# Splitting a fused pass over x into a statistics pass and a projection pass

### What is the reference?

```python
xn = layernorm(x)                       # x: 4 x 4096 x 2048, eps 1e-5
# branch 1: linear recurrence, 256 complex states per sequence
Bu_re, Bu_im = xn @ gB_re.T, xn @ gB_im.T
H_t = A * H_(t-1) + Bu_t                # complex, along the tokens
s = H_re @ C_re.T - H_im @ C_im.T + D * xn
# branch 2: a block with a router
routed = sigmoid(xn @ w_router + b_router) > 0.5
h = xn + (rmsnorm(xn) @ wv + bv) @ wo
mlp = (silu(h2 @ w_gate) * (h2 @ w_up)) @ w_down     # h2 = rmsnorm(h), 5632 wide
out = x + s * silu(where(routed, h + mlp, xn))
```

### What was edited?

Each fused pass becomes two passes over x. The order in P0 is now: statistics of xT in tiles of 128x2048 (1 MB), its rows, its four broadcasts; statistics of xNB, its rows and broadcasts; the B pass of xNB in tiles of 128x1024, its rotation and scan; the B pass of xT. The cast to bf16 is done by VectorE. xT's rotation and scan are emitted after phase 3 of the first half. In phase 5 the first gate load is issued ahead of the wait for h2.

```diff
+    def stats_pass(src, own):
+        for k in range(NK):
+            sl = k % 2
+            if k >= 2:
+                wait("sync", sV, mkv[k - 2])
+                wait("sync", sT, mkt[k - 2])
+            mk_x = dma("sync", sX[sl], xb[sl], src[k * 128:(k + 1) * 128, :])
+            wait("vector", sX[sl], mk_x)
+            mkv[k] = cp("vector", xbf[sl], xb[sl], inc=sV)
+            wait("scalar", sV, mkv[k])
+            mk_sq = act(xsq[sl], xbf[sl], AF.Square, inc=sS)
+            if own:
+                wait("tensor", sX[sl], mk_x)
+                for q in range(4):
+                    mm(ps[q][0:2, :], sw_sb[:, 2 * k:2 * k + 2],
+                       xb[sl][:, q * 512:(q + 1) * 512], k == 0, k == NK - 1)
+            else:
+                wait("tensor", sV, mkv[k])
+                for q in range(4):
+                    mm(ps[q][0:1, :], ones_bf[:, :],
+                       xbf[sl][:, q * 512:(q + 1) * 512], k == 0, k == NK - 1)
+            wait("tensor", sS, mk_sq)
+            for q in range(4):
+                mkt[k] = mm(ps[4 + q][0:1, :], ones_bf[:, :],
+                            xsq[sl][:, q * 512:(q + 1) * 512], k == 0, k == NK - 1,
+                            inc=sT if q == 3 else None)
...
+    def bu_pass(src, mbc, rbc, mk_ps_free):
+        wait("sync", sG, sG.v)
+        wait("sync", sV, sV.v)
+        wait("tensor", sV, mk_ps_free)
+        for qp in range(2):
+            c0 = qp * TS
...
+            if qp == 1:
+                wait("sync", sV, sV.v)
             for k in range(NK):
                 sl = k % 2
...
+                mk_x = dma("sync", sX[sl], xbh[sl],
+                           src[k * 128:(k + 1) * 128, c0:c0 + TS])
+                wait("vector", sX[sl], mk_x)
+                if k >= 2:
+                    wait("vector", sT, mkt[k - 2])
+                mkg_cast[k] = cp("vector", xbf_s[sl], xbh[sl], inc=sV)
+                wait("tensor", sV, mkg_cast[k])
                 for pl in range(4):
...
+                    for q in range(2):
+                        mkt[k] = mm(ps[pl * 2 + q][:, :],
...
+            mk_free = milestone("vector")
+            wait("tensor", sV, mk_free)
+            for di in range(4):
+                stt("vector", upl[di][:, c0:c0 + TS], mbc[:, c0:c0 + TS],
+                    smc(C_BS + di), upl[di][:, c0:c0 + TS], AL.mult, AL.add)
+                tt("vector", upl[di][:, c0:c0 + TS], upl[di][:, c0:c0 + TS],
+                   rbc[:, c0:c0 + TS], AL.mult)
...
+    nb_free, nb_fv = bu_pass(xNB.ap(), mnb_bc, rnb_bc, mk_ps0)
+    rotate_scan(None)
...
-    fused_pass(xT.ap(), True)
+    ow_free, ow_fv = bu_pass(xT.ap(), m_bc, r_bc, nb_free)
+
+    def lru_tail_own():
+        rotate_scan([smc(C_GI + i) for i in range(4)])
+        for i in range(4):
+            cp("vector", g_bf[:, i * T:(i + 1) * T], upl[i])
+        milestone("vector")
...
+            mk_wg = dma("gpsimd", sWv[slw],
+                        wring[slw].rearrange("p (k c) -> p k c", k=NK),
+                        gate_p[j].rearrange("k p c -> p k c"))
             if j < 2:
                 wait("gpsimd", sV, mk_h2tt)
                 wait("gpsimd", sS, mk_h2[0])
-            mk_wg = dma("gpsimd", sWv[slw],
-                        wring[slw].rearrange("p (k c) -> p k c", k=NK),
-                        gate_p[j].rearrange("k p c -> p k c"))
...
         mk_v_last = phase3(s)
+        if s == 0:
+            lru_tail_own()
```

More of the change, by code:

```diff
@@ L306, in build_nc @@
     milestone("vector")
+    xb = [arF(64 + 8 * i, T) for i in range(2)]
+    xbf = [arB(80 + 4 * i, T) for i in range(2)]
+    xsq = [arB(88 + 4 * i, T) for i in range(2)]
     row2 = arF(32, T)
+    row_S1 = arF(40, T)
     row_sx2 = arF(48, T)
     row_tmp = arF(56, T)
[L311 to L322, removed]
-    onescol = arF(140, 1)
+    def stats_pass(src, own):
+        mkv = {}
+        mkt = {}
+        for k in range(NK):
[23 more added lines that the diff above has]
+                            inc=sT if q == 3 else None)
+        return mkt[NK - 1]
@@ new lines, in build_nc, with bcast @@
+    ps_rd = {}
+    def bcast(row_ap, dst, qn=4):
+        mk_ev = None
+        for q in range(qn):
+            bank = 6 + (q % 2)
+            wait("tensor", sV, ps_rd.get(bank, 0))
+            mk1 = mm(ps[bank][:, :], ones1[:, :], row_ap[:, q * 512:(q + 1) * 512],
+                     True, True, inc=sT)
+            wait("vector", sT, mk1)
+            mk_ev = cp("vector", dst[:, q * 512:(q + 1) * 512], ps[bank][:, :],
+                       inc=sV)
+            ps_rd[bank] = mk_ev
+        return mk_ev
@@ new lines, in build_nc @@
+    pmark("P0stats_own")
+    wait("tensor", sSm, mk_small)
+    mk_os = stats_pass(xT.ap(), True)
+    wait("vector", sT, mk_os)
+    for q in range(4):
+        cp("vector", row2[0:2, q * 512:(q + 1) * 512], ps[q][0:2, :])
+    for q in range(4):
+        cp("vector", row_sx2[0:1, q * 512:(q + 1) * 512], ps[4 + q][0:1, :])
+    mk_ev = milestone("vector")
+    wait("sync", sV, mk_ev)
+    mk_s1 = dma("sync", sH[0], row_S1[0:1, :], row2[1:2, :])
+    rowm = row2[0:1, :]
+    tsc("vector", rowm, rowm, INV_D, AL.mult)
@@ new lines, in build_nc @@
+    mk_m = milestone("vector")
+    wait("scalar", sV, mk_m)
+    mk_m2 = act(row_tmp[0:1, :], rowm, AF.Square, inc=sS)
+    wait("vector", sS, mk_m2)
+    stt("vector", row_sx2[0:1, :], row_sx2[0:1, :], INV_D, row_tmp[0:1, :],
+        AL.mult, AL.subtract)
+    tsc("vector", row_tmp[0:1, :], row_sx2[0:1, :], 1e-5, AL.add)
+    mk_v = milestone("vector")
+    wait("scalar", sV, mk_v)
+    mk_sq = act(row_tmp[0:1, :], row_tmp[0:1, :], AF.Sqrt, inc=sS)
+    wait("vector", sS, mk_sq)
+    op("vector", lambda E: E.reciprocal(row_tmp[0:1, :], row_tmp[0:1, :]))
@@ new lines, in build_nc @@
+    mk_r = milestone("vector")
+    wait("tensor", sV, mk_m)
+    bcast(rowm, m_bc)
+    wait("tensor", sV, mk_r)
+    bcast(row_tmp[0:1, :], r_bc)
+    tsc("vector", rowm, row_sx2[0:1, :], 1e-5, AL.add)
+    op("vector", lambda E: E.reciprocal(rowm, rowm))
+    tt("vector", rowm, row_sx2[0:1, :], rowm, AL.mult)
+    tsc("vector", rowm, rowm, 1e-6, AL.add)
+    mk_v = milestone("vector")
+    wait("scalar", sV, mk_v)
+    mk_sq = act(rowm, rowm, AF.Sqrt, inc=sS)
+    wait("vector", sS, mk_sq)
+    op("vector", lambda E: E.reciprocal(rowm, rowm))
@@ new lines, in build_nc @@
+    tt("vector", rowm, rowm, row_tmp[0:1, :], AL.mult)
+    mk_rr = milestone("vector")
+    wait("tensor", sV, mk_rr)
+    bcast(rowm, rr1_bc)
+    onescol = arF(140, 1)
+    op("vector", lambda E: E.memset(onescol, 1.0))
+    mk_oc = milestone("vector")
+    wait("tensor", sV, mk_oc)
+    mk_S2 = None
+    for k in range(NK):
+        mk_S2 = mm(ps[5][0:1, 0:1], sw_sb[:, 2 * k + 1:2 * k + 2], onescol,
+                   k == 0, k == NK - 1, inc=sT if k == NK - 1 else None)
+    wait("vector", sT, mk_S2)
@@ new lines, in build_nc @@
+    cp("vector", small[0:1, C_T1:C_T1 + 1], ps[5][0:1, 0:1])
+    wait("vector", sH[0], mk_s1)
+    tsc("vector", row_tmp[0:1, :], m_bc[0:1, :], small[0:1, C_T1:C_T1 + 1],
+        AL.mult)
+    tt("vector", row_tmp[0:1, :], row_S1[0:1, :], row_tmp[0:1, :], AL.subtract)
+    tt("vector", row_tmp[0:1, :], row_tmp[0:1, :], r_bc[0:1, :], AL.mult)
+    tsc("vector", row_tmp[0:1, :], row_tmp[0:1, :], br_sb[0:1, 0:1], AL.add)
+    tsc("vector", row_tmp[0:1, :], row_tmp[0:1, :], 0.0, AL.is_gt)
+    mk_msk = milestone("vector")
@@ new lines, in build_nc @@
+    wait("tensor", sV, mk_msk)
+    bcast(row_tmp[0:1, :], mask_bc)
+    pmark("P0stats_nb")
+    fence(("tensor",))
+    mk_ns = stats_pass(xNB.ap(), False)
+    wait("vector", sT, mk_ns)
+    for q in range(4):
+        cp("vector", row2[0:1, q * 512:(q + 1) * 512], ps[q][0:1, :])
+    for q in range(4):
+        cp("vector", row_sx2[0:1, q * 512:(q + 1) * 512], ps[4 + q][0:1, :])
+    tsc("vector", rowm, rowm, INV_D, AL.mult)
+    mk_m = milestone("vector")
+    wait("scalar", sV, mk_m)
+    mk_m2 = act(row_tmp[0:1, :], rowm, AF.Square, inc=sS)
@@ L324, in build_nc @@
+    wait("vector", sS, mk_m2)
+    stt("vector", row_sx2[0:1, :], row_sx2[0:1, :], INV_D, row_tmp[0:1, :],
+        AL.mult, AL.subtract)
+    tsc("vector", row_sx2[0:1, :], row_sx2[0:1, :], 1e-5, AL.add)
+    mk_v = milestone("vector")
+    wait("scalar", sV, mk_v)
+    mk_sq = act(row_sx2[0:1, :], row_sx2[0:1, :], AF.Sqrt, inc=sS)
+    wait("vector", sS, mk_sq)
+    op("vector", lambda E: E.reciprocal(row_sx2[0:1, :], row_sx2[0:1, :]))
+    mk_rnb = milestone("vector")
     mnb_bc = arF(120, T)
@@ L325, in build_nc @@
     rnb_bc = arF(128, T)
[L326 to L402, removed]
@@ new lines, in build_nc @@
+    wait("tensor", sV, mk_m)
+    bcast(rowm, mnb_bc)
+    wait("tensor", sV, mk_rnb)
+    bcast(row_sx2[0:1, :], rnb_bc)
+    wait("tensor", sBc, mk_bcat)
+    fence(("tensor",))
+    mk_bs = None
+    for pl in range(4):
+        for k in range(NK):
+            mk_bs = mm(ps[3][:, pl:pl + 1],
```

(145 more changed lines are left out.)

### What does the profiler show before the change?

The page is one execution under the profiler, slowest core; times in us unless marked ns, Lnnn a source line. Parts: engine busy times, 40 slices in busy tenths (PEclk is TensorE's granted clock), DMA queues, the critical chain, the costliest instruction groups (busy, mean ns, idle before and its releaser), DMA issues.

```text
span 3723.3 us, 32929 instructions; the slowest of 8 cores (3702.1 to 3723.3 us)
## 1 busy us (share of the span) xinstructions
PE 2840.0 (76%) x11755; PEld 1157.9 (31%) x11992; DVE 1100.7 (30%) x1608; ACT 514.2 (14%) x746; POOL 362.9 (10%) x311
## 2 busy tenths in 40 slices
PE   4483844418885999999588782977599999968887
PEld 0110100103332444444233330433244444423333
DVE  5355144450252010100334435025201010144344
ACT  3341322122112000000000002111200000000000
POOL 0000000001111111111001000110111111111010
PEclk8796866759997999999798895998799999988998
DMA  3230211136767887786776873776877887678776
GB/s 74 46 86 24 69 29 29 31 90 68 102 102 136 79 79 72 77 79 68 101 111 100 116 109 107 69 100 102 138 75 73 79 79 73 63 115 115 113 100 101
DMA packets 740370, 314.69 MB, mean 85 GB/s; under 512 B 683890, under 2 KB 685938, under 8 KB 740210
## 3 DMA queue, kind: packets, MB, share of 16 engines
q0 software_dynamic: 679728, 178.28, 48.9%
q1 hardware_dynamic: 60482, 134.30, 12.5%
HBM read 457.23 MB, written 33.55 MB: 132 GB/s over the span
## 4 chain that ended last, share of the span: by engine, by line
PE 61%; DMA 16%; DVE 12%; issue 5%; ACT 3%; PEld 1%; PEldq 1%; DVEq 1%; ACTq 0%; POOL 0%; SPq 0%; POOLq 0%
PE ps L150 61%; DMA arena<-down_p 9%; DVE arena L154 5%; ACT arena L171 2%; DMA arena<-wv_p 2%; DMA arena<-wo_p 1%; DMA arena<-xNB 1%; PEld ps L150 1%; DVE arena L158 1%; DMA arena<-up_p 1%; DMA arena<-xT 1%; PEldq L184 1%; DVE arena L387 1%; DVEq L118 1%; DVE arena L473 1%
## 5 line engine op out<-in xcount | busy, mean ns | idle before, releaser
L150 PE MATMUL ps<-arena 128*128 128x512 bf16 x11027 | 2549.9, 389 | 498.1 <-DMA arena<-down_p 192.0
L150 PEld LDWEIGHTS ps<-arena 128*128 128x128 bf16 x11264 | 1106.3, 100 | 1948.0 <-issue 723.1
L154 DVE TENSOR_TENSOR arena<-arena,ps 128x512 bf16<-128x512 f32 (+1 forms) x304 | 208.9, 687 | 1274.3 <-ACT arena L171 1122.9
L171 ACT ACTIVATE arena<-arena 128x512 bf16<-128x512 f32 (+4 forms) x374 | 249.9, 668 | 1526.9 <-DVE arena L178 893.7
L154 DVE TENSOR_TENSOR arena<-arena,m_bc 128x512 f32<-128x512 f32 (+1 forms) x128 | 122.7, 958 | 793.3 <-PE ps L150 473.6
L150 PE MATMUL ps<-arena,sw_sb 128*1 128x512 f32 (+1 forms) x416 | 201.9, 598 | 100.5 <-DVE arena L174 54.3
L171 ACT ACTIVATE arena<-ps 128x512 f32<-128x512 f32 x200 | 119.4, 597 | 1109.8 <-PE ps L150 1095.7
L144 POOL DMA_DIRECT2D arena<-gate_p x88 | 100.6, 1144 | 1126.6 <-PE ps L150 993.9
L154 DVE TENSOR_TENSOR arena<-arena 128x512 f32<-128x512 f32 (+8 forms) x260 | 188.3, 724 | 35.0 <-DMA hspill<-arena 12.8
L150 PE MATMUL ps<-arena,ones 1*128 1x512 f32 x56 | 50.9, 1013 | 183.5 <-DVE m_bc L174 96.3
L144 POOL DMA_DIRECT2D arena<-down_p x64 | 85.9, 1343 | 780.6 <-PE ps L150 780.6
(11 more groups left out here) (58 smaller groups left out, 484.6 us busy)
## 6 DMA issues: line engine op xcount, KB each, us to landing
arena<-gate_p POOLq DMA_DIRECT2D x88, 512.0 KB, 6.6
arena<-up_p POOLq DMA_DIRECT2D x88, 512.0 KB, 8.4
arena<-down_p POOLq DMA_DIRECT2D x64, 704.0 KB, 9.4
arena<-xT SPq DMA_DIRECT2D x128, 256.0 KB, 3.7
arena<-xT SPq DMA_DIRECT2D x64, 512.0 KB, 5.4
arena<-xNB SPq DMA_DIRECT2D x64, 256.0 KB, 3.2
arena<-wv_p POOLq DMA_DIRECT2D x32, 512.0 KB, 6.6
arena<-wo_p POOLq DMA_DIRECT2D x32, 512.0 KB, 6.9
```

The source lines that it names most:

```text
L150: E.matmul(o, l, r, start=a, stop=b), inc=inc)
L154: E.tensor_tensor(o, a, b, al), inc=inc)
L171: E.activation(o, i, f, bias=b, scale=s), inc=inc)
```

### How fast was the old version?

| | |
|---|---|
| time, median of 2 runs | 3775.84 us (3730.56 to 3821.11) |
| profiled execution, its own time | 3724.83 us |
| its span on the slowest core | 3723.3 us |
| TensorE matmul busy | 2840.0 us (76%) |
| VectorE busy | 1100.7 us (30%) |
| ScalarE busy | 514.2 us (14%) |
| mean granted TensorE clock, all cores | 0.875 to 0.880 |
| chain that ended last | TensorE 61%, DMA 16%, VectorE 12%, issue 5% |

### Did it help?

The kernel now needs 1.0% less time.

| | before | after |
|---|---|---|
| time, median | 3734.49 us (10 runs) | 3686.92 us (11 runs) |
| ratio after / before | | 0.9897, 95% interval 0.9876 to 0.9919 |
| profiled span, slowest core | 3723.3 us | 3694.0 us |
| HBM read | 457.23 MB | 490.79 MB |
| first wv_p load of phase 3, mean of 8 cores | 774.7 us | 738.6 us |

The kernel became 1.0% faster, some 38 us. The slowest core is core 2 before and core 1 after, so stages are compared on means over the cores or on one and the same core where that matters.

What follows compares the result with a forecast made beforehand. Before the first large matmul stage, waits between engines, not any engine, were taken as the bound. Saving 32 us in P0 and 10 in phase 5, with perhaps 10 given back, led to 3695 us, from 3725 less 30; range 3625 to 3800.

Steps and rivals of the forecast that it cites:

- The sum for P0: All work before phase 3, from the end of the tables: 637 us against 669, so 32 saved although x is read twice.
- the own rows: Row work of the own half before phase 3: reciprocals 40 us, four broadcasts 34, other row work and evictions 41; 115 together.
- the neighbour's rows: Row work and broadcasts of the neighbour's half, before phase 3: 54 us.
- the two B passes: Before phase 3, each loads x again in 32 tiles of about 2.7 us, with evictions and LayerNorm correction: 126 us, twice 252.
- The statistics passes: Statistics of both halves before phase 3: 88 us for the own half, 80 for the neighbour's.
- the rotation: The neighbour's rotation and scan before phase 3, with scans of four times 1.27 us: 48 us.
- the own statistics: First pass after the tables: 16 tiles of 1 MB, two buffers, 5.5 us each, TensorE's 4.3 us beneath: 88 us.
- The 669 us: The two fused passes of the kernel before, from the tables' end at 111.7 us to phase 3's first load at 780.3.
- The work moved under phase 3: Own rotation and scan, 52 us, moved out of P0 under phase 3's matmuls, where VectorE is idle.
- The half-clock risk: Statistics and B passes starved: TensorE at half clock, 1 MB tiles 8 us; adds 80 and 50 us, time about 3830.
- the gate prefetch: Phase 5: gate weights fetched before the wait for h2 take 5 of TensorE's 12.2 us wait off per half, 10 together.
- The 10 us kept back for drains and semaphore hops: Unpriced drains and semaphore hops of the new order, which may give back 10 us of the saving.

### Why was the prediction right?

The main cause of the gain is one moved piece of work. The rotation, scan and cast of the own half left P0, the part before phase 3, and run on VectorE under the matmuls of phase 3 (wv). With this work put back before phase 3 the split kernel took 3738.1 us, a ratio of 1.0023 (0.9984 to 1.0062) to the kernel before: the gain of 1.0% is gone. Splitting the fused pass gained nothing by itself. The prediction said as much ("although x is read twice: the own rotation and scan (52 us) moves under phase 3's matmuls"), and the time, 3686.9 us against 3695 predicted, lies inside its range.

- The sum for P0. Predicted were 637 us in place of 669; on core 1 it is 633 us from the end of the tables to phase 3 (631 us by stages, 88 + 104 + 83 + 42 + 131 + 47 + 136, counted from 115 us on), and over the eight cores phase 3 begins 36 us earlier, against 32 forecast. The terms missed singly and cancelled out, which is luck: the own rows took 104 us against 115, the neighbour's rows 42 against 54, the two B passes 131 and 136 against 126 each. The statistics passes (88 and 83 against 88 and 80) and the rotation (47 against 48) were met. In the own rows, the 34 us for four broadcasts are 3 more than 16 pairs of 0.975 us matmuls give; in the split kernel a matmul of this kind took 1.07 us, which does give 34. A reciprocal of 2048 took 12.94 us, while four of 512 take 4 x 3.34 = 13.4, as priced.
- The price of the own statistics was right, its picture only half. The sum has loads of 5.5 us back to back with TensorE's 4.3 us beneath. In the chain of core 1 the two take turns, a load of 5.0 to 6.5 us, then mostly 4.5 us of matmuls, then the next load, about 10.5 us for each two tiles: with two buffers a load waits for the matmuls of the tile whose buffer it fills. So TensorE's time is not hidden there, it is nearly half of the pace.
- What stood under the tables was left out. The 669 us were called the time of the two fused passes, but the kernel before had done the first of the eight quarters under the tables, between 24 and 69 us (38 us of matmuls before 115 us, against 6 us in the split kernel, whose casts stand behind the tables on VectorE). The forecast was not harmed, since both sums count from the end of the tables.
- The work moved under phase 3 costs nothing there. VectorE's busy time in that stage rose from 39.2 to 89.6 us and the stage took 187 us on average before and after. The move was priced at 52 us; putting it back delayed phase 3 by 45 us on average.
- The half-clock risk did not come. The prediction's strongest way to end slower was TensorE at half clock and 1 MB tiles of 8 us; the tiles landed in 5.0 to 5.5 us, and the granted clock was 0.92 in the own statistics, 0.67 in the neighbour's and 0.80 in the B passes. What the 0.67 in the neighbour's statistics cost was not measured; TensorE was busy for 50 of the 83 us, and the stage took 3 us more than predicted.
- The step that failed is the gate prefetch: the first gate load of phase 5, issued ahead of the wait for h2, was to take 5 of the 12.2 us off that TensorE waits there for its weights, in each half, 10 in all. It is worth nothing that the trace shows. GpSimd's first gate load was never held by the wait that it was moved ahead of. The fence at the head of phase 5 makes GpSimd wait for every DMA semaphore, and the spill of h into hspill lands last, after h2 is done. On every core and in both halves GpSimd's idle time before that load ends on the hspill transfer, in the kernel before, in the split one and in the kernel before with the prefetch alone, and from the load to the next matmul it takes 11.4, 11.2 and 11.3 us on average. With the prefetch alone the time was 3712.3 us, a ratio of 0.9978 (0.9951 to 1.0006), which by itself leaves it open.
- The 10 us kept back for drains and semaphore hops did not show up as such: P0 took 633 us on core 1 where its terms gave 637. In the forecast they cancelled the 10 us of the prefetch, so by luck two wrong terms left the total right.

What the prediction read only in part is what the fused pass lost its time on. It named both, TensorE stopped for the row statistics and VectorE's rotation and scan, and gave no size to either. In the kernel before, ScalarE copied each own quarter's scan result to g_bf, and the copies of the first two quarters stood in its queue ahead of a later quarter's casts. So ScalarE, and behind it TensorE, waited for VectorE's scan: ScalarE for 79 us in these two places (148 us with the last two quarters, behind which no casts stand), and TensorE for ScalarE 60.7 us in the own pass, of which 48 went with the copies. The Trainium skill, "PSUM — Partial Sum Buffer", "Engine vs sequencer instructions", says that the queues of ScalarE, VectorE and GpSimd are strictly first in, first out; the trace agrees: ScalarE's copy waited up to 39.8 us for the scan, and ScalarE did no cast of the next quarter in that time.

With only these copies made by VectorE, the fused kernel took 3680.1 us, ratio 0.9863 (0.9805 to 0.992), as good as the split one, with nothing moved out of P0. With the rotation and scan of all own quarters moved behind phase 3 and the passes left fused, it took 3659.3 us, ratio 0.9833 (0.9765 to 0.9901), and phase 3 began at 692.7 us on average, 46 us before that of the split kernel. So with the same work moved, the split form is the dearer one by 46 us of P0. With nothing moved its P0 is only 9 us longer than that of the fused form, because the fused form lost about 50 us to the copies in the wrong queue.

What makes the split form dearer was not tested. It reads x twice, but it also gives the casts to VectorE, behind the tables. The stretch that the fused form has under the tables, from 24 to 69 us, is 45 us long; by this estimate the place of the casts alone could be worth as much as the 46 us. No run has the split kernel with the casts on ScalarE.

The move in the fused kernel was expected to take 92 us off. Four of its cores show that (phase 3 began 90 us earlier, the spans were 100 us shorter), while the time, which the slowest core sets, fell by about 62 us; in the profiled execution the slow cores ran at a lower clock (0.67 against 0.76 in the neighbour's pass on two of them). Why their clock was lower stays open.

### What carries over to other kernels?

Before restructuring a pass, list what stands in each engine's queue between a late result and the next tile's work; a copy of 0.6 us that waits for a scan can stop two engines, and giving it to the engine that made the result was worth as much here as the whole rewrite. Work whose result is first read several stages later (here in phase 6) belongs under a stage in which its engine idles, and the rows show that in advance (VectorE 39 of 187 us in phase 3). A load moved ahead of a wait gains only if that wait was the one that ended last, so look for the releaser of the issue itself, and count the fences ahead of it. When a piece of work changes its engine, as the casts did here, look at what stands ahead of it in the new queue: behind the tables it lost the overlap that it had.

### What did the runs show of the hardware that was not expected?

- 1 MB loads of 128 rows of 8 KB landed in 5.5 us (xT) and 5.0 us (xNB) at the median, each from two buffers, and the 512 KB loads of the B passes in 4.9 and 4.7 us: half the bytes saved about a tenth of the time or less. Yet 512 KB loads at the start of phase 3 in the kernel before landed in 3.7 us, so the size alone does not give the time. The stages with 1 MB tiles moved 167 and 177 GB/s, those with 512 KB tiles 128 and 124, but the latter hold the evictions and corrections, in which hardly anything is loaded; in a stretch without them (440 to 480 us, core 1) it was 166 to 191 GB/s.
- The granted clock differed between cores that ran the same program in one execution: 0.76 on core 2 and 0.67 on core 6 over the same 225 us of the fused kernel with the scan moved, with 131.9 and 147.5 us of matmuls.
